# Start of a sequence-mixing and expert kernel: the input projection's bias products in two halves around the sum for the weights' scale, and the scan parameters' test behind the first turns of x

### What is the reference?

```python
# for x: (16, 512, 256)
u = layernorm(layernorm(x), eps) * g_in + bias_in     # bias_in -> the bias products
p = clip(u @ W_in.T, -5, 5)                           # 256 -> 768: six column blocks of 128
x_ssm, gate = split(p, 2)
A = clip(-exp(clip(A_log, -5, 0)), -2, -0.01); decay = 0.9 * A
h = clip(h * decay + 0.1 * x_ssm[t] * B, -5, 5)       # scan over 512 steps, 8 states a channel
y = clip((h * C).sum(-1), -5, 5)
x = x + layernorm(clip((y * tanh(gate)) @ W_out.T, -5, 5)) * g_out + bias_out
r = layernorm(x)                                      # then 8 experts, the best 2 of each token
x = x + sum_e w_e(r) * (silu(r @ w1_gate[e].T) * (r @ w1_up[e].T)) @ w2[e].T
```

### What was edited?

The bias products are issued in two halves of three column blocks. The first half stands at the head of PE's list and waits only for the weights and the bias to land; the sum for the input weights' scale comes behind it, then the second half, then the turns of x. The product that carries the parameters' test goes to another PSUM bank (HB[2], instead of the bank of the bias products), so PE no longer waits there for ACT's copy of the biases. The diff also brings a second table of steps for the first sequences (`AT_FIRST`, the same entries as `AT`); with `FIRST = 0` no sequence takes it, the starts of the sequences are the multiples of 12 that they were, and the shorter grid leaves out only empty steps.

```diff
+    START = (0, 12, 24, 36, 48, 60, 72, 84, 96, 108, 120, 132, 144, 156, 168, 180)
+    FIRST = 0
-    GRID = range(max(AT.values()) + SECTIONS * max(NB, len(TILES_IN_STEP) + 1))
+    GRID = range(max(max(AT.values()) + START[-1], SECTIONS * len(TILES_IN_STEP) + TILES_FROM) + 1)
+    def section(name, b):
+        return START[b] + (AT_FIRST if b < FIRST else AT)[name]
+
     def due(name, at):
 
-        b, rest = divmod(at - AT[name], SECTIONS)
-        return (b,) if rest == 0 and AHEAD.get(name, 0) <= b < NB else ()
+        return [b for b in range(AHEAD.get(name, 0), NB) if section(name, b) == at]
...
-        m_viol = PM[:, 140:141]
+        m_viol = HB[2][:, 0:1]
...
+            def bias_products(j0, j1):
+                for j in range(j0, j1):
+                    for k in range(KD):
+                        ins = pe.matmul(m_bias[:, j:j + 1], wi[:, k, j * P:(j + 1) * P], bin_[:, k:k + 1],
+                                        start=(k == 0), stop=(k == KD - 1))
+                return ins
+
+            pe.wait_ge(s_wi, 48)
+            bias_products(0, NC)
             pe.wait_ge(s_pool0, 18)
             pe.wait_ge(s_wi_sq, 1)
             pe.matmul(m_square[:, 0:1], onesf[:], wi_square[:], start=True, stop=True).then_inc(s_wi_sum, 1)
+            bias_products(NC, 2 * NC).then_inc(s_bias_mm, 1)
             turn_x(0, 0)
             turn_x(0, 1)
-            pe.wait_ge(s_wi, 48)
-            for j in range(2 * NC):
-                for k in range(KD):
-                    ins = pe.matmul(m_bias[:, j:j + 1], wi[:, k, j * P:(j + 1) * P], bin_[:, k:k + 1],
-                                    start=(k == 0), stop=(k == KD - 1))
-            ins.then_inc(s_bias_mm, 1)
             pe.wait_ge(s_setup, SETUP)
-            pe.wait_ge(s_biascopy, 1)
             pe.matmul(m_viol, onesf[:], viol[:], start=True, stop=True).then_inc(s_ready, 1)
```

More of the change, by code:

```diff
@@ L94, in build @@
     }
+    AT_FIRST = {
+        "load_x": 0, "stats_x": 16, "root_x": 20, "norm_x": 21, "turn_x_0": 22, "turn_x_1": 24, "high_x_0": 25,
[4 rows of a table added]
+        "clip_out_1": 42, "stats_out": 42, "bias": 43, "norm_out": 43, "root_out": 44, "store": 45, "gain": 45,
+        "residual": 45, "stats_r": 45, "root_r": 45, "norm_r": 46, "turn_r_0": 47, "copy_r_0": 48,
+        "turn_r_1": 48, "copy_r_1": 49, "router": 49, "logits": 52, "exponentials": 53, "choose": 55,
+        "ranks": 55, "place": 59, "scatter_0": 61, "scatter_1": 63, "scatter_2": 64, "list_tiles": 65,
+    }
+    START = (0, 12, 24, 36, 48, 60, 72, 84, 96, 108, 120, 132, 144, 156, 168, 180)
+    FIRST = 0
     WEIGHTS_AT = {"load": 30, "squares": 37, "scale": 39, "low": 42}
@@ L134, in build @@
     for j in range(NT):
-        earliest = placed_by[j] * SECTIONS + AT["scatter_2"] + 3
+        earliest = section("scatter_2", placed_by[j]) + 3
         turn = max(3 * j - TURN_AHEAD, 0, min(t for t, at in third_at.items() if at >= earliest + 1))
@@ L1230, in turns_before @@
             def turns_before(name, b):
-                return sum((AT[turn] + q * SECTIONS, ORDER_PE.index(turn)) < (AT[name] + b * SECTIONS, ORDER_PE.index(name))
+                return sum((section(turn, q), ORDER_PE.index(turn)) < (section(name, b), ORDER_PE.index(name))
                            for turn in ("turn_r_0", "turn_r_1") for q in range(NB))
             def halves_before(name, b):
-                return sum((AT[half] + q * SECTIONS, ORDER_PE.index(half)) < (AT[name] + b * SECTIONS, ORDER_PE.index(name))
+                return sum((section(half, q), ORDER_PE.index(half)) < (section(name, b), ORDER_PE.index(name))
                            for half in ("unproject_0", "unproject_1") for q in range(NB))
```

### What does the profiler show before the change?

One profiled execution on the slowest core, in us unless ns is written; L12 is line 12 of the kernel. 1 busy time (PEld: TensorE's weight loads), 2 busy tenths in 40 slices (PEclk: granted clock), 3 DMA queues, 4 the chain that ended last, 5 costly groups with the idle time before them and its releaser, 6 DMA issues.

```text
span 983.2 us, 25517 instructions
## 1 busy us (share of the span) xinstructions
PE 874.7 (89%) x7033; PEld 701.8 (71%) x7033; DVE 730.0 (74%) x1866; ACT 575.6 (59%) x963; POOL 499.2 (51%) x454
## 2 busy tenths in 40 slices
PE   4847648569899999999999999999999999999994
PEld 3434525436787887778777887788878888888883
DVE  5778797878979797979788978878776655555551
ACT  4686576446656666675757576755555544455441
POOL 3031653633546574748384756655756534343333
PEclk9858667578999999999999999999999999999997
DMA  7352552433365445644654555445646565434410
GB/s 255 71 175 86 152 188 50 109 81 84 94 94 122 77 108 91 140 81 90 108 117 82 114 97 100 94 77 96 105 89 114 93 137 87 71 58 63 70 21 0
DMA packets 160195, 96.86 MB, mean 99 GB/s; under 512 B 105664, under 2 KB 153664, under 8 KB 160064
## 3 DMA queue, kind: packets, MB, share of 16 engines
q0 software_dynamic: 35040, 42.63, 25.2%
q1 hardware_dynamic: 125024, 52.59, 22.2%
HBM read 41.73 MB, written 46.88 MB: 90 GB/s over the span
## 4 chain that ended last, share of the span: by engine, by line
PE 56%; DVE 20%; ACT 8%; issue 6%; POOL 3%; DVEq 3%; ACTq 1%; DMA 1%; SPq 1%; POOLq 0%
PE HB L1351 9%; PE HB L1354 9%; PE HB L1352 9%; PE HB L1366 4%; PE HB L1368 4%; PE HB L1370 4%; DVE stats L827 3%; PE PM L1276 2%; DVEq L1061 2%; ACT rbuf L643 2%; PE PG L1308 2%; DVE stage L1066 2%; PE PU L1253 2%; PE PG L1309 2%; PE PG L1311 2%
## 5 line engine op out<-in xcount | busy, mean ns | idle before, releaser
L607 POOL DMA_INDIRECT out<-stage,tb x142 | 230.8, 1626 | 170.1 <-ACT stage L736 110.8
L1351 PE MATMUL HB<-stage,w1h 128*128 128x256 f16 x1136 | 281.4, 274 | 5.8 <-issue 2.8
L1352 PE MATMUL HB<-stage,w1h 128*128 128x256 f16 x1136 | 281.3, 274 | 0.0
L1354 PE MATMUL HB<-stage,w1l 128*128 128x256 f16 x1136 | 218.5, 274 | 0.0
L1066 DVE SCALAR_TENSOR_TENSOR stage<-HB,up_scale,stage 128x512 f32<-128x512 f32 x142 | 106.3, 748 | 145.3 <-ACT stage L719 101.9
L586 POOL TENSOR_TENSOR rstd<-var,mhalf 128x4 f32<-128x4 f32 x48 | 65.9, 1373 | 257.3 <-DVE var L907 130.6
L576 POOL DMA_INDIRECT placed_rows<-rbuf,slot x128 | 153.7, 1200 | 41.3 <-issue 36.7
L727 ACT CAST stage<-stage 128x512 f16<-128x512 f32 x142 | 87.4, 615 | 136.7 <-DVE stage L1066 136.7
L719 ACT ACTIVATE stage<-HB,w_inv 128x512 f32<-128x512 f32 x142 | 97.4, 686 | 72.9 <-PE HB L1354 60.7
L1351 PEld LDWEIGHTS HB<-stage,w1h 128*128 x1136 | 111.9, 98 | 28.2 <-issue 11.2
L1352 PEld LDWEIGHTS HB<-stage,w1h 128*128 x1136 | 111.8, 98 | 16.6
(11 more groups left out here) (195 smaller groups left out, 1573.6 us busy)
## 6 DMA issues: line engine op xcount, KB each, us to landing
xa<-placed_rows SPq DMA_DIRECT2D x284, 64.0 KB
xb<-x SPq DMA_DIRECT2D x16, 512.0 KB, 4.3
stage<-w_t SPq DMA_DIRECT2D x8, 1024.0 KB, 5.0
xb<-bout POOLq DMA_DIRECT2D x16, 512.0 KB, 6.2
out<-xb SPq DMA_DIRECT2D x16, 512.0 KB, 3.0
stage<-w_t SPq DMA_DIRECT2D x8, 512.0 KB, 5.8
placed_rows<-pad_row SPq DMA_DIRECT2D x9, 266.0 KB, 3.9
out<-stage,tb POOLq DMA_INDIRECT x142, 3.9
```

What stands on the lines that cost most here:

```text
L607: pool.indirect_dma_start(out=out_rows, out_offset=bass.IndirectOffsetOnAxis(ap=tb_token[n][:, g, :], axis=0), in_=y_out[i][:, g, :], in_o ...
L1351: pe.matmul(out_ap, w1h[:, k, cols], xt[i][:, k, :], start=(k == 0), stop=False)
L1352: pe.matmul(out_ap, w1h[:, k, cols], xt[i][:, KD + k, :], start=False, stop=False)
L1354: ins = pe.matmul(out_ap, w1l[:, k, cols], xt[i][:, k, :], start=False, stop=(k == KD - 1))
```

### How fast was the old version?

| what | value |
|---|---|
| time, median of 3 executions | 988.13 us (984.45 to 988.31) |
| the profiled execution: its own time / its span | 984.99 us / 983.2 us |
| PE busy | 874.7 us, 89% of the span |
| DVE busy | 730.0 us, 74% |
| ACT busy | 575.6 us, 59% |
| POOL busy | 499.2 us, 51% |
| chain of work that ended last, by engine | PE 56%, DVE 20%, ACT 8%, issue 6% |
| mean granted TensorE clock | 0.931 |

### Faster or slower?

New time over old: 0.9965, so close to no change.

| | before | after |
|---|---|---|
| time, median of 13 executions | 985.46 us (984.45 to 988.31) | 982.14 us (980.54 to 984.51) |
| the profiled execution: its own time / its span | 984.99 / 983.2 us | 984.51 / 982.7 us |
| PE busy | 874.7 us, 89% | 873.7 us, 89% |
| mean granted TensorE clock | 0.931 | 0.935 |
| chain of work that ended last | PE 56%, DVE 20%, ACT 8%, issue 6% | PE 55%, DVE 21%, ACT 8%, issue 6% |

The ratio of after to before is 0.9965, with a 95% interval of 0.9954 to 0.9976: 985.46 x 0.0035 is a gain of 3.4 us, between 2.4 and 4.5 us (the two medians themselves are 3.3 us apart).

What follows compares the result with a forecast made beforehand. The prediction took PE's fixed-order queue to bound the start, with the steps behind as a chain of engine work in unchanged order: 988.1 - 2.0, about 986 us, range 981.5 to 990.

Steps and rivals of the forecast that it cites:

- First projection near 18, up to 2.9 us earlier: Start of the kernel, PE's queue: without 5.12 us of bias products behind the turns, the first projection starts near 18, not 20.83.
- The first half of the products doesn't hold up the sum for the weights' scale: Head of PE's list: a first half of about 2.56 us runs from 7.64 to 10.2, before the sum.
- ACT's conversion of the output weights, ahead of the first evacuation in ACT's list, cuts the lead: ACT's list: conversion moves from 22.21 to about 21.75 at best; the third projection waits, leaving between 0.5 and 2.9 us.
- The 2 us that remain at the end: Start of the kernel: 2 us taken as its gain, from between 0.5 and 2.9 us.
- The lead reaches the end: Steps behind the start: a chain of engine work in unchanged order, so the 2 us should reach the end.
- The way to the other side: Low-clock stages: shifted PE bursts and gaps make expert tiles lose more than the start wins; near 993 us, slower 0.11.

### Why was the prediction right in its path and too small in one term?

**The main cause.** The kernel is 3.4 us faster (medians of 985.46 and 982.14 us; ratio 0.9965, 0.9954 to 0.9976) because 5.1 us of bias products no longer stand between the turns of x and the first projection in PE's queue. The first projection starts at 17.85 us instead of 20.83. The products held it up in two ways: in before PE worked on them until 19.30, and ACT waited for them for 4.33 us, until 19.33, before it could go on to the squares of the output weights, whose sum PE had to issue, at 20.38, ahead of the projection. In after that sum ran at 17.00. The products' new places alone, with the parameters' test left as it was, gave 0.9968 (0.9957 to 0.9979); the test's new bank alone gave 1.0006 (0.9995 to 1.0016). Issuing half of the products early while all of them still ran behind the turns gave 1.0002 (0.9993 to 1.0011), so it is their leaving the old place that counts.

**First projection near 18, up to 2.9 us earlier, since its last input is ready by then: right.** It came 2.98 us earlier. The bound was the low part of x, which DVE finished at 17.83 before and 17.79 after. The turns did start 1 us later (13.47 instead of 12.41), under DVE's work on the weights, and cost nothing.

**The first half of the products doesn't hold up the sum for the weights' scale: right, and it matters.** The sum started at 10.49 (10.54 before). With all products in one piece ahead of it, it started at 12.77, the first projection only at 19.33, and the gain shrank to 1.4 us (0.9986, 0.9974 to 0.9999). The split is worth about half the lead at the first projection.

**ACT's conversion of the output weights, ahead of the first evacuation in ACT's list, cuts the lead: right in kind, too strong in size.** The prediction let it leave as little as 0.5 us, with the conversion near 21.75 at best. It moved from 22.21 to 21.54, and PE stood idle for 0.55 us before the third projection, so that 0.55 of the 2.98 us were lost and not 2.5. In before the conversion had held nothing up: ACT was through with it and waited 0.44 us for PE before the first evacuation at 23.59. With the conversion moved behind the first evacuation that idle time was gone and the norm of the second sequence came 0.55 us earlier, 26.12 instead of 26.67.

**The 2 us that remain at the end: the term that was too small.** The prediction took 2 us from between 0.5 and 2.9 for what remains of the start, without a row that chose between them, and so 988.1 - 2.0, about 986 us, as the time. Where the start is over, at the norm of the second sequence, the lead is 29.08 - 26.67 = 2.4 us; the measured gain is 3.4 us (2.4 to 4.5). The forecast 0.2% and the measured 0.35% are both inside the half per cent, and 982.14 us lies at the lower end of the range of 981.5 to 990. Most of that distance is no matter of the change: of the 3.9 us between 986 and 982.14, 2.7 come from the time taken for before, a median of 3 executions, 988.13, where 13 gave 985.46. The 986 us itself is above the 985.46, so the time lies in the range by the range's width and not by that sum; the fair comparison is of the gains, 2.0 us forecast and 3.4 measured.

**Where the rest beyond 2.4 us comes from is settled only in part.** In the profiled execution the lead grows to 2.84 us at the first sequence's norm of the residual and to 3.29 us by 213 us. The granted clock may have a part in that: PE ran low from 35.4 to 42.4 us before and from 32.0 to 39.0 us after, some 3.4 us earlier, while the work was ahead by less than 2.9. So from 39.0 to 42.4 us the granted clock is 0.99 after against 0.51 before. In the busy times by stretch this is, for before:

```profile
39.00:42.40 3.40, 3.40 (x16) 2.05 (x15) 2.38 (x10) 2.47 (x3) 0.86 (x1) 0.51 0.00 0
```

and for after:

```profile
39.00:42.40 3.40, 3.40 (x27) 2.44 (x26) 2.07 (x3) 0.81 (x2) 1.42 (x3) 0.99 0.00 0
```

The numbers are the stretch, its length, the busy time and count of PE, PE's weight loads, DVE, ACT and POOL, and then the granted clock. With the conversion of the output weights moved behind the first evacuation the clock there was 0.94 and the lead stayed at 2.95 us, so that this clock lengthens the lead is argued and not shown. And with the products' new places alone the lead, 2.2 us at the norm of the second sequence, was only 2.0 us at the first sequence's norm of the residual, and that kernel gained 3.2 us all the same. So no single trace accounts for the last microsecond; the 2.4 us of the start lie at the edge of the measured interval, and the interval is as wide as what is left.

**The lead reaches the end: right over many executions, not within each.** Seven kernels were measured against the one before: the change, its two parts alone and four variants. Their leads at the norm of the second sequence were -0.3, 0.2, 0.9, 2.2, 2.4, 2.4 and 3.0 us, and the gains that went with them -0.6, -0.2, 1.4, 3.2, 2.7, 3.4 and 3.0 us, each known to within 0.9 to 1.5 us. Within one execution the lead moves. With the load of the second expert's weights held back by 6 us, which otherwise is the kernel after, the lead at the norm of the residual was 2.69 us at 61 us, 4.69 at 173 and 2.69 again at 298. That kernel gained 2.7 us (0.9973, 0.9962 to 0.9983), so the earlier load is not what carries most of the gain; whether it has a part in the rest, the intervals don't tell.

**The way to the other side, a low clock that falls at other places and costs more than the start wins: seen, but too small to turn the sign.** In the profiled execution of after, the longest of its 13, two stretches of 3.4 us at a granted clock of 0.52 and 0.51, which the profiled execution of before ran at 1.00, went with a lead that fell from 3.29 us at 213 us to 0.72 us at 300 us. That is 2.6 us in one execution, and the spread of the executions is 4 us in both kernels. Between 220 and 257 us after has no more low clock than before: from 220 to 233.5 us before ran at 0.75 and after at 1.00, but there after has 3 us in which PE is idle, and in the two short stretches PE was busy all the time. Other executions go the same way: with the conversion moved behind the first evacuation the two stretches ran at 0.57 and 0.56, and the lead fell from 2.96 us at 213 us to 0.49 us at 300 us; with the load held the first of them ran at 1.00, and the lead was 3.87 us at 213 us and still 4.01 us at 252 us. That the place of the low stretches is the cause is read from these traces; no run set it.

The Trainium skill, "TensorE: Matmul & The Clock Gate", section "What's actually happening", says that the clock gate is half closed by default and that activity opens it, and that the moment varies for the same kernel. The traces agree with the default: 512-column products start 0.43 us apart in the first projection and 0.22 us apart later, which are the levels of 1.2 and 2.4 GHz. They also agree with the variation: with the same order on PE the spacing changed at 21.9 us after and at 23.4 us with the products' places alone.

### What carries over to other kernels?

In a queue of fixed order, look for work whose result is needed late but which stands between two links of the path; its price here was the time from the last input of the next link (17.83 us) to that link's start (20.83 us), not its own 5.1 us. When it is moved into an earlier gap, cut it at the next link that has to pass through: one uncut piece gave back half of the lead. Then follow the lead through the next engine's list as well, since 0.55 us of it waited for an unrelated conversion there.

### What did the runs show of the hardware?

PE was occupied by one-column products and by turns for most of the time from 7.61 to 15.6 us in after, and the 512-column products of the projection kept the spacing of 0.43 us (1.2 GHz) until 21.9 us. In the kernel before with the first half of the products issued twice, PE also worked from 7.66 us on, and the spacing changed only at 24.8 us, close to the 25.3 us of the kernel before; in both the rise came behind the first projection, which started at 20.83 us. The granted clock's column shows 1.00 from 17.8 to 21.8 us in both kernels, over products 0.43 us apart, so there the spacing of the products is the better witness.
